# A graph attention layer on one core: the first four steps of the weighted sum, their masks and their scaled rows, rearranged

## The chip, the cores and the metric

The kernel runs on one core of one Trainium2 chip. The metric is the device time of one execution in microseconds (us); the median of several runs is compared. Five engines run their own instruction streams and meet at semaphores: PE (TensorE, matrix products), DVE (VectorE), ACT (ScalarE), POOL (GpSimd) and SP (SyncE, which here only issues DMAs).

## The reference

4096 nodes with 128 features each, a 4096 x 4096 matrix `adj` of zeros and ones, a weight matrix `W` and a vector `a`:

```python
h = inp @ W
a1 = a[:OUT_F, 0]
a2 = a[OUT_F:, 0]
s1 = h @ a1
s2 = h @ a2
e = jax.nn.leaky_relu(s1[:, None] + s2[None, :], negative_slope=ALPHA)
att = jnp.where(adj > 0, e, NEG_INF)
att = jax.nn.softmax(att, axis=1)
h_prime = att @ h
return jax.nn.elu(h_prime)          # then: x = layernorm(x + this)
```

The kernel never builds the exponential of the 4096 x 4096 matrix. With one number per row (`r`) and two per column (`q`, `f`), the exponential of the leaky sum is, up to a factor of the row that the softmax cancels, `f * max(r, q)`. The factor `f` is multiplied into the rows of h (the tiles `y`, whose column 128 holds `f` itself, so that the same product gives the softmax's denominator), and a mask decides by a minimum: `p = min(max(r, q), mask)`, with mask 0 where there is no edge.

## The kernel before

**Tiles.** Output rows are worked in 4 chunks of 1024 (`CHUNKS`, `ROWS`), neighbours in 32 steps of 128 (`STEPS`). A step k of a chunk is one DVE instruction that makes the tile `p` (128 neighbours x 1024 rows, line 552, function `weigh`) and 8 products on PE (line 799, `add_up`), each of 128 rows, summed in PSUM over the 32 steps. A product in 32-bit floats shows as two MATMUL instructions, so a step is 16 of them. Two steps share a unit of `adj` (1 MB of int32), which ACT turns into a bf16 mask (line 412, `mask`): `Relu(OPEN * adj)`, with `OPEN` = 1e27, so an edge opens the minimum wide.

**Rings.** SP loads `adj` into 4 slots, ACT fills 4 mask slots, DVE fills 8 `p` slots; PE uses them in order. Order is by hand: each engine's instructions stand in the order in which its block is written, and each wait is on a semaphore counted by the producer.

**The start.** SP loads x transposed (`xT`, 5 pieces; pieces 3 to 5 are chunks 1 to 3), then slot 0 of `adj` in two halves, then slots 1 to 3. PE makes h and both scores chunk by chunk (line 771); a chunk's products from the third on wait until the chunk two before is copied out of PSUM. Copies of h go to DVE for chunks 0 and 2 (line 516) and to ACT for chunks 1 and 3 (line 386). ACT also sums x (line 380, `sum_of_x`). When the last chunk's scores are there, DVE finds the largest score (lines 524 to 537) with help of PE (line 789), writes `q_bias` and `f_bias`, and ACT makes `r` for the first chunk in three pieces (line 398, `first_rows`: columns 0 to 255, 768 to 1023, 256 to 767), `q` (line 404) and `f` (line 406).

**Steps 0 to 3 of the first chunk.** DVE makes the mask of step 0 (line 545), cuts each piece of `r` down to `CUT` = exp(61) (line 557), and weighs it (line 563); then it makes the mask of step 1 and weighs steps 1 to 3 whole (line 552). POOL scales `y` for steps 0 and 1, then for 2 and 3 (line 296, `make_y`). ACT makes the two masks of steps 2 and 3 (line 437), the second only when DVE has made both masks of steps 0 and 1; SP's loop of further `adj` loads (line 270) starts on what that second mask signals. Then ACT alternates: four tiles of `y` (line 416, `first_y`), a mask, four tiles of `y`, a mask, and so on.

## Time and profile before

| | us |
|---|---|
| median of 3 runs | 256.66 (256.12 to 256.85) |
| the profiled execution's own time | 255.65 |
| its span, first to last instruction | 253.5 |
| PE busy | 244.0 (96% of the span) |
| DVE busy | 211.0 (83%) |
| ACT busy | 146.8 (58%) |
| POOL busy | 35.1 (14%) |
| PE's part of the chain that ended last | 88% (84% on line 799) |

PE's matrix products fill the span; the chain that ended last is the work followed back from the last instruction to whatever released each step. Most of what is not PE in it lies in the first 20 us and in the last 19. The profile's times count from the start of the span; the profiled execution's own time is 2.15 us longer than its span, and the median is 1.01 us above that.

### The profile page before, as it was taken

The numbers are of one execution on the slowest core, as the hardware profiler recorded it, in microseconds if no ns is written. First come the engines' busy times: TensorE is split into PE (matmuls) and PEld (weight loads), VectorE is DVE, ScalarE is ACT, GpSimd is POOL, SyncE is SP. The second block draws the span as 40 slices with busy tenths as digits, with TensorE's granted clock in tenths as the row PEclk, the third lists the DMA queues.
The fourth block names the chain that finished last, engine by engine and source line by source line (L and its number), as shares of the span: only waits on it lengthen the run. The fifth ranks groups of instructions, "written<-read, shape, count | busy, mean of one in ns | idle before, by whom it ended". The sixth has DMA issues, their size and how long they took to land.

```text
span 253.5 us, 5593 instructions
## 1 busy us (share of the span) xinstructions
PE 244.0 (96%) x2136; PEld 239.4 (94%) x2136; DVE 211.0 (83%) x329; ACT 146.8 (58%) x135; POOL 35.1 (14%) x48
## 2 busy tenths in 40 slices
PE   7968999999999999999999999999999999999991
PEld 3948999999999999999999999999999999999991
DVE  1489888984889998997779997997679997998874
ACT  3769999635683863776630863776630863750252
POOL 0040001200003232000003233000002133000252
PEclk9999999999999999999999999999999999999999
DMA  6995999999999699999991299999992199700011
GB/s 211 393 415 226 424 345 408 400 403 416 429 421 421 240 390 419 326 406 421 384 341 72 61 408 419 309 407 427 371 335 81 49 398 374 255 5 3 1 54 32
DMA packets 12290, 75.44 MB, mean 298 GB/s; under 512 B 1376, under 2 KB 2416, under 8 KB 4080
## 3 DMA queue, kind: packets, MB, share of 16 engines
q1 hardware_dynamic: 10944, 69.74, 70.5%
q0 software_dynamic: 1184, 5.26, 5.1%
q8 instruction: 12, 0.20, 0.3%
q10 hardware_dynamic: 144, 0.20, 0.3%
q14 instruction: 6, 0.05, 0.1%
HBM read 73.07 MB, written 2.11 MB: 297 GB/s over the span
## 4 chain that ended last, share of the span: by engine, by line
PE 88%; DVE 5%; issue 2%; DMA 1%; POOL 1%; ACT 1%; DVEq 0%; POOLq 0%
PE ps L799 84%; PE ps L771 3%; DMA weights<-packed 1%; DVE resid L719 1%; POOL rstd L357 1%; DVE p_ring L563 1%; DVE stats L727 1%; DVE part_sum L713 1%; DVE p_ring L552 1%; ACT exp_h L484 0%; DVE r L557 0%; ACT res L493 0%; DVE moments L731 0%; DVE num L707 0%; DVE mask_ring L545 0%
## 5 line engine op out<-in xcount | busy, mean ns | idle before, releaser
L799 PE MATMUL ps<-y,p_ring 128*128 (+1 forms) x1984 | 223.7, 275 | 2.4 <-POOL y L296 1.0
L799 PEld LDWEIGHTS ps<-y,p_ring 128*128 128x128 f32 x1984 | 222.3, 192 | 3.5 <-POOL y L296 1.4
L552 DVE SCALAR_TENSOR_TENSOR p_ring<-r,q,mask_ring 128x1024 f32<-128x1024 f32 x123 | 156.6, 1319 | 21.0 <-PE ps L799 14.4
L412 ACT ACTIVATE mask_ring<-adj_ring 128x2048 bf16<-128x2048 int32 x62 | 117.0, 1905 | 52.2 <-DVE p_ring L552 41.2
L324 POOL TENSOR_TENSOR h_new<-num,scale 128x1024 f32<-128x1024 f32 x3 | 8.4, 2800 | 108.1 <-issue 76.1
L431 ACT ACTIVATE exp_h<-h_new 128x1024 f32<-128x1024 f32 x3 | 3.2, 1058 | 25.4 <-POOL h_new L324 25.4
L610 DVE TENSOR_SCALAR res<-resid,moments,rstd 128x128 f32<-128x128 f32 x25 | 6.8, 341 | 5.4 <-POOL rstd L337 4.7
L479 ACT ACTIVATE open_h<-ps 128x128 f32<-128x128 f32 (+1 forms) x6 | 1.9, 309 | 13.2 <-DVE floored L697 13.2
L416 ACT ACTIVATE y<-y 128x128 f32<-128x128 f32 x28 | 8.8, 386 | 0.0
L799 PE MATMUL ps<-y,xT 128*128 128x129 f32 x64 | 8.1, 275 | 0.0
L337 POOL TENSOR_TENSOR rstd<-var_eps,power 128x8 f32<-128x8 f32 x3 | 7.6, 2549 | 0.3
L771 PEld LDWEIGHTS ps<-weights,xT 128*128 128x128 f32 x64 | 7.3, 191 | 0.3 <-DVE weights L506 0.3
L799 PEld LDWEIGHTS ps<-y,xT 128*128 128x128 f32 x64 | 7.6, 192 | 0.0
L771 PE MATMUL ps<-weights,xT 128*128 128x130 f32 x64 | 7.5, 278 | 0.0
L582 DVE SCALAR_TENSOR_TENSOR num<-h_sum,empty,ps 128x128 f32<-128x128 f32 x24 | 6.6, 337 | 0.0
L380 ACT ACTIVATE x_copy<-xT 128x1024 f32<-128x1024 f32 x4 | 4.2, 1060 | 3.3 <-DMA xT<-x_cols 3.2
L333 POOL TENSOR_SCALAR var_eps<-moments 128x8 f32<-128x8 f32 x3 | 3.5, 1153 | 17.2 <-DVE moments L604 17.2
L493 ACT ACTIVATE res<-resid,shift,rstd 128x128 f32<-128x128 f32 x7 | 3.2, 489 | 3.7 <-POOL shift L361 3.7
L352 POOL TENSOR_SCALAR var_eps<-moments 128x1 f32<-128x1 f32 (+1 forms) x5 | 1.2, 231 | 27.7 <-DVE moments L731 27.5
L600 DVE BATCH_NORM_STATS2 stats<-resid 128x6 f32<-128x128 f32 x24 | 4.9, 276 | 0.0
L552 DVE SCALAR_TENSOR_TENSOR xT<-r,q,mask_ring 128x1024 f32<-128x1024 f32 x4 | 4.9, 1276 | 0.0
L751 PE MATMUL ps<-warm 128*128 128x512 bf16 x7 | 3.1, 618 | 1.2 <-DVE warm L500 1.2
(79 smaller groups left out, 70.5 us busy)
## 6 DMA issues: line engine op xcount, KB each, us to landing
adj_ring<-adj SPq DMA_DIRECT2D x63, 1024.0 KB, 7.5
x_sb<-x_rows POOLq DMA_DIRECT2D x4, 512.0 KB, 11.8
xT<-x_cols SPq DMA_DIRECT2D x3, 512.0 KB, 6.6
r<-r_dram POOLq DMA_DIRECT2D x1, 1536.0 KB, 11.1
out<-res POOLq DMA_DIRECT2D x3, 512.0 KB, 6.5
adj_ring<-adj SPq DMA_DIRECT2D x2, 512.0 KB, 8.5
xT<-x_cols SPq DMA_DIRECT2D x1, 384.0 KB, 4.4
out<-res SPq DMA_DIRECT2D x5, 64.0 KB, 1.6
```

The lines of the kernel that those rows point to most:

```text
L324: nc.gpsimd.tensor_tensor(rows_of(h_new, tiles).rearrange("p (n c) -> p n c", c=P), rows_of(num, tiles).rearrange("p (n c) -> p n c", c=P) ...
L333: nc.gpsimd.tensor_scalar(var_eps[:, t], moments[:, t, 1], EPS, None, ALU.add).then_inc(var_ready, 1)
L337: nc.gpsimd.tensor_tensor(rstd[:, t], var_eps[:, t], power[:, t], ALU.pow).then_inc(rstd_ready, 1)
L380: nc.scalar.activation(x_copy[:], xT[:, c * ROWS:(c + 1) * ROWS], ACT.Identity, accum_out=x_part[:, c:c + 1]).then_inc(xsum_done, 1)
L412: nc.scalar.activation(mask_ring[:, s], adj_ring[:, s], ACT.Relu, scale=OPEN).then_inc(mask_ready, 1)
L416: return nc.scalar.activation(y3[:, t, 0:P], y3[:, t, 0:P], ACT.Copy, scale=column)
L552: nc.vector.scalar_tensor_tensor(p_tile, rows, q_col, m, ALU.max, ALU.min).then_inc(p_ready, 1)
L582: u = nc.vector.scalar_tensor_tensor(num[:, n * P:(n + 1) * P], h_sum[:], empty[:, n:n + 1], a[:, n, 0:P], ALU.mult, ALU.add)
L600: u = nc.vector.bn_stats(stats[:, n], resid[:, n * P:(n + 1) * P])
L610: u = nc.vector.tensor_scalar(res[:, c % 2, cols], resid[:, cols], moments[:, n, 0:1], rstd[:, n:n + 1], ALU.subtract, ALU.mult)
L771: m = nc.tensor.matmul(acc(c)[:, n, 0:HW], xT[:, t * P:(t + 1) * P], w_ext, start=True, stop=True)
L799: m = nc.tensor.matmul(sums_of(c, n)[:, 0:YW], p_of(c, k)[:, n * P:(n + 1) * P], y_tile, start=(first and slot == 0), stop=True, skip_grou ...
```

## The change

Eight edits, all in the first 25 us:

- ACT, not POOL, scales the first four tiles of `y`: tile 0 behind `f`, tile 1 behind the last piece of `r`, tiles 2 and 3 behind the masks of steps 2 and 3.
- `CUT` becomes 2^88, which bf16 holds exactly, and the masks of steps 0 and 1 become `(adj > 0) * CUT`. Their minimum thus cuts too, and `r` is used uncut in steps 0 and 1.
- `r` is cut in step 2, in two halves, for all later use.
- DVE makes the mask of step 0 while PE makes the last chunk of h, and that of step 1 behind `f_bias`.
- DVE weighs steps 1 to 3 in halves of 512 rows; PE waits for each half, and for `y` one tile at a time.
- The copy of h's chunk 2 moves from DVE to ACT; ACT sums chunk 2 of x ahead of its first copy of h.
- ACT makes the second of its first two masks without waiting for DVE's; SP waits for DVE's two masks ahead of its loop.
- Of ACT's alternation, each four tiles of `y` (groups 1 to 3) now follow a mask later.

```diff
+HALVED = 2 * PAIR
-CUT = float(np.exp(np.float64(LIFT + 1.0)))
+CUT = 2.0 ** 88
@@ sync
+            sp.wait_ge(first_mask, PAIR)
             with sp.Fori(1, CHUNKS * TURNS) as turn:
@@ gpsimd
-            def make_y(tiles):
-                nc.gpsimd.tensor_tensor(y3[:, tiles, 0:P], y3[:, tiles, 0:P],
-                                        f[:, tiles].unsqueeze(2).broadcast_to([P, tiles.stop - tiles.start, P]), ALU.mult
-                                        ).then_inc(y_ready, 1)
-            pool.wait_ge(qf_ready, 2)
-            pool.wait_ge(h_copied[0], 1)
-            make_y(slice(0, 2))
-            make_y(slice(2, Y_GROUP))
@@ scalar
             sum_of_x(0)
             sum_of_x(1)
+            sum_of_x(2)
             copy_h(1)
-            sum_of_x(2)
             sum_of_x(3)
+            copy_h(2)
             copy_h(3)
...
+            def scale_y(t):
+                return nc.scalar.activation(y3[:, t, 0:P], y3[:, t, 0:P], ACT.Copy, scale=y3[:, t, P:P + 1])
+            act.wait_ge(qf_ready, 2)
+            act.wait_ge(h_copied[0], 1)
+            scale_y(0).then_inc(y_ready, 1)
             first_rows(1)
             first_rows(2)
+            scale_y(1).then_inc(y_ready, 1)
...
             for k in range(PAIR):
                 act.wait_ge(adj_landed[1], 16)
-                if k == 1:
-                    act.wait_ge(first_mask, PAIR)
                 m = nc.scalar.activation(mask_ring[:, 1, k], adj_ring[:, 1, k], ACT.Relu, scale=OPEN)
...
+            scale_y(2)
+            scale_y(3).then_inc(y_ready, 1)
+            mask(2, 16)
             first_y(1)
-            mask(2, 16)
+            mask(3, 16)
             first_y(2)
-            mask(3, 16)
             first_y(3)
@@ vector
             copy_scores(2)
-            copy_h(2)
...
             nc.vector.tensor_scalar(peak[:], ident, part_max[:, 0:1], None, ALU.mult).then_inc(peak_set, 1)
+            def first_mask_of(k):
+                dve.wait_ge(first_adj[k], 16)
+                nc.vector.tensor_scalar(mask_ring[:, 0, k], adj_ring[:, 0, k], 0.0, CUT, ALU.is_gt, ALU.mult).then_inc(first_mask, 1)
+            first_mask_of(0)
             dve.wait_ge(h_summed, CHUNKS)
...
-            first_mask_of(0)
+            first_mask_of(1)
+            def weigh_piece(k, cols):
+                m = mask_ring[:, k // PAIR, k % PAIR, cols]
+                return nc.vector.scalar_tensor_tensor(p_ring[:, k, cols], r[:, cols], q[:, k:k + 1], m, ALU.max, ALU.min)
+            dve.wait_ge(qf_ready, 1)
+            dve.wait_ge(first_mask, 1)
             for piece, cols in enumerate(R_PIECES):
                 dve.wait_ge(r_raw, piece + 1)
-                nc.vector.tensor_scalar(r[:, cols], r[:, cols], CUT, None, ALU.min).then_inc(r_ready, 1)
...
-                nc.vector.scalar_tensor_tensor(p_ring[:, 0, cols], r[:, cols], q[:, 0:1], mask_ring[:, 0, 0, cols],
-                                               ALU.max, ALU.min).then_inc(p_ready if last else piece_ready, 1)
-            first_mask_of(1)
+                weigh_piece(0, cols).then_inc(p_ready if last else piece_ready, 1)
+            dve.wait_ge(first_mask, 2)
+            for k in range(1, HALVED):
+                if k == PAIR:
+                    dve.wait_ge(second_mask, 1)
+                if k == PAIR + 1:
+                    dve.wait_ge(mask_ready, 2)
+                for half in range(2):
+                    cols = slice(half * HALF, (half + 1) * HALF)
+                    if k == PAIR:
+                        dve.wait_ge(p_ready, PAIR)
+                        nc.vector.tensor_scalar(r[:, cols], r[:, cols], CUT, None, ALU.min).then_inc(r_ready, 1)
+                        dve.wait_ge(r_ready, half + 1)
+                    weigh_piece(k, cols).then_inc(p_ready if half else piece_ready, 1)
@@ tensor
-                    if c == 0 and k == 2:
-                        pe.wait_ge(y_ready, 2)
+                    elif c == 0 and k < HALVED:
+                        pe.wait_ge(y_ready, min(k + 1, 3))
+                        pe.wait_ge(piece_ready, k + 2)
+                        add_up(c, k, range(TILES // 2), y3[:, k, 0:YW], False)
+                        tiles = range(TILES // 2, TILES)
```

Where the instructions stand now. First ACT, from the sum of x's chunk 1 to the masks of steps 2 and 3 (`y<-scores` is `f`, `y<-y` the scaling of a tile of `y`, `y<-ps` a copy of h); before:

```order
L380 ACTIVATE x_copy,x_part<-xT 128x1024 [waits xsum_done,xT_landed2]
L386 COPY y<-ps 128x8x128 [waits scores_copied,h_summed]
L380 ACTIVATE x_copy,x_part<-xT 128x1024 [waits xsum_done,xT_landed3]
L380 ACTIVATE x_copy,x_part<-xT 128x1024 [waits xsum_done,xT_landed4]
L386 COPY y<-ps 128x8x128 [waits scores_copied,h_summed]
L398 ACTIVATE r<-ps,q_bias 128x256 [waits s1_summed,bias_ready]
L404 ACTIVATE q<-scores,q_bias 128x32 [waits scores_copied]
L406 ACTIVATE y<-scores,f_bias 128x32 [waits bias_ready]
L398 ACTIVATE r<-ps,q_bias 128x256 [waits s1_summed]
L398 ACTIVATE r<-ps,q_bias 128x512 [waits s1_summed]
L437 ACTIVATE mask_ring<-adj_ring 128x1024 [waits adj_landed1]
L437 ACTIVATE mask_ring<-adj_ring 128x1024 [waits first_mask,adj_landed1]
```

And after, on the same engine at the same place:

```order
L370 ACTIVATE x_copy,x_part<-xT 128x1024 [waits xsum_done,xT_landed3]
L376 COPY y<-ps 128x8x128 [waits scores_copied,h_summed]
L370 ACTIVATE x_copy,x_part<-xT 128x1024 [waits xsum_done,xT_landed4]
L376 COPY y<-ps 128x8x128 [waits scores_copied,h_summed] x2
L389 ACTIVATE r<-ps,q_bias 128x256 [waits s1_summed,bias_ready]
L395 ACTIVATE q<-scores,q_bias 128x32 [waits scores_copied]
L397 ACTIVATE y<-scores,f_bias 128x32 [waits bias_ready]
L401 ACTIVATE y<-y 128x128 [waits h_copied_even,qf_ready]
L389 ACTIVATE r<-ps,q_bias 128x256 [waits s1_summed]
L389 ACTIVATE r<-ps,q_bias 128x512 [waits s1_summed]
L401 ACTIVATE y<-y 128x128
L431 ACTIVATE mask_ring<-adj_ring 128x1024 [waits adj_landed1] x2
```

The sum that waits for the fourth piece of `xT` has moved ahead of the first copy of h, a third copy and two scalings of `y` have come in, and the second mask has lost its wait for `first_mask`.

DVE, from `f_bias` to step 2; before:

```order
L540 TENSOR_SCALAR f_bias<-top 128x1
L545 TENSOR_SCALAR mask_ring<-adj_ring 128x1024 [waits first_adj0]
L557 TENSOR_SCALAR r<-r 128x256 [waits r_raw]
L563 SCALAR_TENSOR_TENSOR p_ring<-r,q,mask_ring 128x256 [waits r_ready,first_mask,qf_ready]
L557 TENSOR_SCALAR r<-r 128x256 [waits r_raw]
L563 SCALAR_TENSOR_TENSOR p_ring<-r,q,mask_ring 128x256 [waits r_ready]
L557 TENSOR_SCALAR r<-r 128x512 [waits r_raw]
L563 SCALAR_TENSOR_TENSOR p_ring<-r,q,mask_ring 128x512 [waits r_ready]
L545 TENSOR_SCALAR mask_ring<-adj_ring 128x1024 [waits first_adj1]
L552 SCALAR_TENSOR_TENSOR p_ring<-r,q,mask_ring 128x1024 [waits first_mask]
L552 SCALAR_TENSOR_TENSOR p_ring<-r,q,mask_ring 128x1024 [waits second_mask]
```

And after:

```order
L541 TENSOR_SCALAR f_bias<-top 128x1
L525 TENSOR_SCALAR mask_ring<-adj_ring 128x1024 [waits first_adj1]
L555 SCALAR_TENSOR_TENSOR p_ring<-r,q,mask_ring 128x256 [waits r_raw,first_mask,qf_ready]
L555 SCALAR_TENSOR_TENSOR p_ring<-r,q,mask_ring 128x256 [waits r_raw]
L555 SCALAR_TENSOR_TENSOR p_ring<-r,q,mask_ring 128x512 [waits r_raw]
L555 SCALAR_TENSOR_TENSOR p_ring<-r,q,mask_ring 128x512 [waits first_mask]
L555 SCALAR_TENSOR_TENSOR p_ring<-r,q,mask_ring 128x512
L573 TENSOR_SCALAR r<-r 128x512 [waits p_ready,second_mask]
L555 SCALAR_TENSOR_TENSOR p_ring<-r,q,mask_ring 128x512 [waits r_ready]
L573 TENSOR_SCALAR r<-r 128x512 [waits p_ready]
L555 SCALAR_TENSOR_TENSOR p_ring<-r,q,mask_ring 128x512 [waits r_ready]
```

The three cuts have gone from between the pieces of step 0, the mask of step 1 from between steps 0 and 1, and two cuts of 512 have come in front of the halves of step 2.

## Rows read from the trace of the kernel before

**Rows 1.** Chain that ended last, in order of time: start us, us, what.

```profile
20.42 18.13 PE ps L799 x160
...
38.89 195.66 PE ps L799 x1752
```

**Rows 2.** The page, part 5: group, count, busy us, mean ns of one, idle before.

```profile
L799 PE MATMUL ps<-y,p_ring 128*128 (+1 forms) x1984 | 223.7, 275 | 2.4 <-POOL y L296 1.0
```

**Rows 3.** Timeline, 0 to 14 us: start, duration, engine, line, what, idle before.

```profile
5.15 7.53 PE L771 MATMUL ps<-weights,xT 128*128 128x130 f32 x64
...
7.04 1.06 ACT L380 ACTIVATE x_copy<-xT 128x1024 f32<-128x1024 f32 x1 [0.24 <-DMA xT<-x_cols]
...
8.00 0.19 ACT L380 ACTIVATION_READ_ACCUMULATOR x_copy<-xT 128x1 f32 x1
...
9.41 1.01 ACT L386 COPY y<-ps 128x1024 f32<-128x1024 f32 x1 [1.22 <-DVE scores L513]
...
12.72 0.17 DVE L528 TENSOR_REDUCE part_max<-ps 128x1 f32<-128x8 f32 x1
```

**Rows 4.** Timeline of the queue of SP, the first loads.

```profile
2.14 0.43 SPq L262 DMA_DIRECT2D xT<-x_cols  x1
...
3.09 1.32 SPq L264 DMA_DIRECT2D adj_ring<-adj  x2
```

**Rows 5.** DMA issues of the first 5 us: count, size, median us from issue to landing.

```profile
xT<-x_cols SPq DMA_DIRECT2D x3, 512.0 KB, 6.6
adj_ring<-adj SPq DMA_DIRECT2D x2, 512.0 KB, 8.5
```

**Rows 6.** Timeline, 14 to 21 us, all engines.

```profile
14.44 0.68 DVE L545 TENSOR_SCALAR mask_ring<-adj_ring 128x1024 bf16<-128x1024 int32 x1
...
15.09 0.34 ACT L406 ACTIVATE y<-scores,f_bias 128x32 f32<-128x32 f32 x1
...
15.30 1.03 ACT L398 ACTIVATE r<-ps,q_bias 128x256 f32<-128x256 f32 x2
15.46 0.48 DVE L563 SCALAR_TENSOR_TENSOR p_ring<-r,q,mask_ring 128x256 f32<-128x256 f32 x1
15.51 1.54 POOL L296 TENSOR_TENSOR y<-y 128x256 f32<-128x256 f32 x2 [1.38 <-ACT y L406]
...
16.23 1.05 ACT L437 ACTIVATE mask_ring<-adj_ring 128x1024 bf16<-128x1024 int32 x1
...
16.47 0.71 PE L799 MATMUL ps<-y,p_ring 128*128 128x129 f32 x4 [1.01 <-POOL y L296]
16.60 0.72 DVE L563 SCALAR_TENSOR_TENSOR p_ring<-r,q,mask_ring 128x256 f32<-128x256 f32 x1
17.24 0.41 DVE L557 TENSOR_SCALAR r<-r 128x512 f32<-128x512 f32 x1
...
17.69 0.75 DVE L563 SCALAR_TENSOR_TENSOR p_ring<-r,q,mask_ring 128x512 f32<-128x512 f32 x1
...
18.59 1.13 PE L799 MATMUL ps<-y,p_ring 128*128 128x129 f32 x8 [0.50 <-DVE p_ring L563]
19.08 1.29 DVE L552 SCALAR_TENSOR_TENSOR p_ring<-r,q,mask_ring 128x1024 f32<-128x1024 f32 x1
```

**Rows 7.** Timeline of ACT alone, then of DVE alone, 21 to 25 us.

```profile
21.00 0.39 ACT L416 ACTIVATE y<-y 128x128 f32<-128x128 f32 x1
21.29 1.90 ACT L412 ACTIVATE mask_ring<-adj_ring 128x2048 bf16<-128x2048 int32 x1
23.09 1.26 ACT L416 ACTIVATE y<-y 128x128 f32<-128x128 f32 x4
...
23.22 2.48 DVE L552 SCALAR_TENSOR_TENSOR p_ring<-r,q,mask_ring 128x1024 f32<-128x1024 f32 x2 [0.46 <-ACT mask_ring L412]
```

**Rows 8.** Timeline of DVE in the last chunk: a wait for PE, and its last weighing.

```profile
190.79 1.29 DVE L552 SCALAR_TENSOR_TENSOR p_ring<-r,q,mask_ring 128x1024 f32<-128x1024 f32 x1 [0.43 <-PE ps L799]
...
231.87 1.28 DVE L552 SCALAR_TENSOR_TENSOR xT<-r,q,mask_ring 128x1024 f32<-128x1024 f32 x1
```

More of the change, by code:

```diff
@@ L385, in copy_h @@
                 act.wait_ge(scores_copied, c + 1)
-                nc.scalar.copy(y3[:, c * TILES:(c + 1) * TILES, 0:P], acc(c)[:, :, 0:P]).then_inc(h_copied[1], 1)
+                nc.scalar.copy(y3[:, c * TILES:(c + 1) * TILES, 0:P], acc(c)[:, :, 0:P]).then_inc(h_copied[c % 2], 1)
             sum_of_x(0)
             sum_of_x(1)
+            sum_of_x(2)
             copy_h(1)
-            sum_of_x(2)
             sum_of_x(3)
+            copy_h(2)
             copy_h(3)
@@ L412, in mask @@
                 nc.scalar.activation(mask_ring[:, s], adj_ring[:, s], ACT.Relu, scale=OPEN).then_inc(mask_ready, 1)
-            def scale_y(t, column):
-                return nc.scalar.activation(y3[:, t, 0:P], y3[:, t, 0:P], ACT.Copy, scale=column)
             def first_y(group):
@@ L422, in first_y @@
                 for t in range(group * Y_GROUP, (group + 1) * Y_GROUP):
-                    u = scale_y(t, y3[:, t, P:P + 1])
+                    u = scale_y(t)
                 u.then_inc(y_scaled, 1)
@@ L619, in _ @@
                     step = c * STEPS + k
-                    if step == 0:
+                    if step < HALVED:
                         continue
-                    if step == 1:
-                        dve.wait_ge(first_mask, 2)
-                    elif step == PAIR:
-                        dve.wait_ge(second_mask, 1)
-                    elif step == PAIR + 1:
-                        dve.wait_ge(mask_ready, 2)
-                    elif step % PAIR == 0:
+                    if step % PAIR == 0:
                         dve.wait_ge(mask_ready, step // PAIR + 1)
```

7 lines of the change are left out of this document (removed).

## The prediction

> **What bounds the kernel now.** I read the chain of waits first, then the timeline of the start, then the last chunk. The chain shows that PE, once it begins step 1 at 20.42, works to the end of the span without a pause that matters: 160 instructions, a short interlude, 1752 more [rows 1]. 195.66 / 1752 = 0.1117 us an instruction, so a step of 16 takes 1.787 us whatever the others do. Whatever makes PE reach a given step earlier is gained whole, if nothing further on starves it; a faster DVE or ACT alone gains nothing. So the sum is about one number: when PE begins step 4. Now that is 20.42 + 0.10 (the first instruction after a pause costs that much more: four take 0.71 in row 16.47 of [rows 6], where 3 x 0.112 + 0.275 would be 0.61, 0.275 being one instruction with its tail [rows 2]) + 3 x 1.787 = 25.88.
>
> What holds PE until then stands in [rows 6]: POOL's scaling of `y` ends its wait for step 0 at 16.47; step 0's third piece comes at 18.59, behind DVE's cuts and weighings (the same 256 columns take 0.48 us as POOL starts, 0.72 with POOL busy); step 1 comes at 20.42, behind a mask of 0.68 and a whole weighing of 1.29.
>
> **Part by part.**
>
> *ACT's order ahead of `r`: a cost.* The sum of x's chunk 2 now stands ahead of the first copy of h. It needs the fourth piece of `xT`, issued at 2.14 and landed 6.6 later, at 8.74 [rows 4, 5]. The sum takes 1.15 (in [rows 3] from 7.04 to 8.00 + 0.19), so 8.77 to 9.92, and the copy of 1.01 runs from 9.87 to 10.88 instead of 9.41 to 10.42. PE's last chunk of h waits for that copy. Now its 16 instructions are the last of 64 that begin at 5.15 and whose last tail ends at 12.68 [rows 3]; without the tail that is 12.52, so they began at 12.52 - 16 x 0.112 = 10.73; then they begin at about 10.94 and pay the 0.10 of a pause: +0.31. The chain from there (`part_max` at 12.72, the largest score, `q_bias`, `r`, `q`, `f`) moves by the same 0.31, and `f` ends at 15.43 + 0.31 = 15.74. Bounds: 0, if the piece lands before 8.2; 0.45, if the copy starts only after the sum's last write.
>
> The copy of h's chunk 2, 1.01 on ACT behind the sum of chunk 3, ends near 12.9; PE wants it for two short row sums, and the product behind them waits in any case for `part_max`, at 13.03, and what DVE makes of it. So nothing is late by it.
>
> *The masks of steps 0 and 1 leave the path.* DVE, freed of its copy, has reduced the scores of chunks 0 to 2 by about 11.7 (an estimate: chunk 2's products end by 10.73 + 0.16, and three short instructions follow), the first half of `adj`'s slot 0 landed by about 3.09 + 8.5 = 11.6 (8.5 is the median of the two halves [rows 4, 5]), and the mask takes 0.68 [rows 6] until about 12.3; DVE is next wanted at 12.72 + 0.31 = 13.03. The second mask takes 14.75 to 15.43, before `q` is there. No row has the new operations; if they ran at half the rate (1.2 us), the first would still end in time and the second would delay only the first piece, by about 0.2, which the third does not see.
>
> *`y` on ACT.* Tile 0 starts about 0.09 behind `f` and takes 0.39 [rows 7], 15.83 to 16.22, so PE starts at 16.27 (now 16.47). Behind it ACT goes on after 0.29 (four tiles take 1.26 [rows 7]), so the last two pieces of `r`, 1.03 together [rows 6], run from 16.12 to 17.15; now they end at 16.33. This is the price of the move: 0.51 more than the 0.31.
>
> *Step 0 without cuts.* With both masks made, DVE only waits for `r`: the third piece starts at 17.21, takes 0.75 as in row 17.69, ends at 17.96, and PE starts on it 0.15 later, as now (18.44 to 18.59): 18.11 instead of 18.59. Eight instructions hold PE 0.97 (1.13 less the 0.16 tail): step 1 at 19.08.
>
> *Halves, and the cuts in step 2.* A half is 0.75, the next starts 0.08 before its end, as whole weighings do (two take 2.48, one 1.29 [rows 6, 7]). Step 1's halves end at 18.64 and 19.31. Then cut (0.41), half, cut, half, with 0.04 at each wait: step 2's halves at 20.55 and 21.67, step 3's at 22.34 and 23.01, step 4 whole at 24.21. PE wants them at 19.08, 19.97, 20.87, 21.76, 22.65, 23.55 and 24.44. All are in time, the second half of step 2 by only 0.03.
>
> *ACT behind that.* Tile 1 of `y` starts at 17.05; the first mask of steps 2 and 3 at 17.34 (its load had landed by 16.23, where it starts now without waiting), the second, 1.06 long and 0.97 behind the first's start, ends at 19.36; tiles 2 and 3 at 19.95, wanted at 20.87; the mask of unit 2 (1.90) at 21.75, group 1 of `y` (1.26) at 22.91, wanted at 24.44. The mask of unit 3 ends at 24.7 (step 6, wanted at 28.0), that of unit 4 at 29.1, so step 8 is weighed by 30.4, wanted at 31.6: 1.2 to spare, and ACT gains 0.6 a unit on PE from there (1.90 + 1.26 - 0.2 against 3.57). SP's new wait ends at 15.4, long before its loop's first load, which waits for the second mask, so it too goes out a little earlier; only the loop's loads stand behind it.
>
> *The end.* PE's earliness must arrive. DVE's work between chunks in the last chunk is set off by PE's progress (0.43 of waiting for PE at 190.79 [rows 8]) and runs from there to its last weighing, ended at 233.15, so it moves with PE.
>
> **Sum.** Step 4 at 19.08 + 3 x 1.787 = 24.44 instead of 25.88: 1.45 gained, less than the 1.8 that the same changes would give without the later start of h's last chunk. 255.65 - 1.45 = 254.2 for the profiled execution. The median lies 1.01 above that execution, so I take 256.66 - 1.45 = 255.2.
>
> **A rule that speaks against it.** A weighing of 512 takes 0.75 and one of 1024 takes 1.29 [rows 6], so two halves are 0.21 more if none of it overlaps. The Trainium skill, page "VectorE: DVE Perf Modes", section "The TRN2 errata — SBUF-src ops pay a fixed extra latency per instruction", says that each instruction pays such a fixed cost and advises tiles of at least 512 elements. The row agrees that the cost is there; with the rule alone the sum would be that of the first rival, 255.5, with the overlap that whole weighings show it is 255.2.
>
> **Rivals.**
>
> *DVE sets the pace of steps 1 to 4* (the place where that fixed cost would count). If halves do not overlap at all, they end at 18.71, 19.46, 20.7, 21.9, 22.7, 23.4, and step 4, whole, at 24.7: PE begins step 4 at about 24.76, a gain of 1.1, and 255.5. Together with 0.14 for a later copy and 0.1 for a slower first tile of `y`, 0.9: 255.8. For it: the margins of 0.03 and 0.2. Against: whole weighings do overlap.
>
> *The gain is lost at the end.* If DVE's last weighing kept its time, PE, which now takes that tile about 0.6 after it is made (12 steps of 3 row tiles, 72 instructions, end at 234.5, so the last six begin near 233.8), could be at most that much earlier: 256.1. For it: DVE runs without a pause over the last 20 us. Against: the wait for PE at 190.79.
>
> *The waits that `y` inherits* (the slower case). Tiles 2 and 3 of `y` now stand behind ACT's masks, and so behind the load of `adj`'s slot 1; POOL had no such wait. In the trace this load landed by 16.23. If it landed after 17.34 + 0.92 (spare of tile 3), PE's step 2 would wait for it one for one: no gain beyond 18.26 + 1.45 = 19.7, slower by over 0.77 beyond 20.5. At 21 it would be 257.9. For it: only that four megabytes are in flight together. Against: more than 4 us of margin.
>
> **How the numbers follow.** 0.3% of 256.66 is 0.77 us, about what a measurement of this kernel can tell from no change. The forecast, a gain of 1.2 to 1.8, has 0.66; the pace set by DVE, or a larger start cost (0.8 to 1.2), 0.16; the loss at the end or another starving after step 4 (0 to 0.77), 0.14; slower 0.04. So faster 0.82, same 0.14, slower 0.04. The range reaches from a gain of 2.1 (no cost of ACT's order, and 0.3 for the spread of the medians, whose runs lay 0.7 apart) to one of 0.5 (the loss at the end): 254.6 to 256.2.
>
> **What would show it.** Right: PE shows a pause near 10.8, ahead of the last chunk of h; `part_max` at 13.0; PE's step 0 starts near 16.3, its third piece near 18.1, and from there on PE has no pause; ACT no longer waits for DVE between its first masks; POOL has no `y`. Wrong: a pause of PE in step 2 or at step 8; a wait of PE for `y`; `part_max` unmoved (then the cost of ACT's order was imagined) or beyond 13.2; a pause of PE in the last 20 us.

## The result, and the profile after

The changed kernel takes **254.50 us** (median of 4 runs, 253.88 to 254.94) against 256.62 of the kernel before beside it: ratio 0.9909, 95% interval 0.9891 to 0.9927. A second series of the same two kernels gave 254.54 against 256.96, ratio 0.9915 (0.9898 to 0.9933). So it is faster by 2.1 to 2.4 us; 255.2 was predicted, with a range that ended at 254.6. The direction held and the size did not.

The profiled execution of the changed kernel took 254.94 us with a span of 253.1, and ends as before. Its chain of waits (start us, us, what):

```profile
1.68 6.59 DMA xT<-x_cols
8.31 5.64 PE ps L775 x48
...
17.02 1.04 ACT r L389 x2
18.08 0.76 DVE p_ring L555
18.98 19.13 PE ps L803 x168
38.44 195.66 PE ps L803 x1752
```

The last line is that of [rows 1], to the hundredth of a us, 0.45 earlier. The line above it begins eight instructions ahead of step 1, with the four products of step 0's third piece. The first line is new: in this execution the third piece of `xT` landed at 8.27, and PE stood still for it. PE's waits up to 25 us (us in total, times, longest) say the same:

```profile
PE ps L775 <- DMA xT<-x_cols: 1.3, 1, 1.3
...
PE ps L803 <- ACT y L401: 0.4, 1, 0.4
PE ps L803 <- DVE p_ring L555: 0.4, 2, 0.2
```

That 1.3 does not come from the change (in a repeat of the same kernel, a_again below, the piece landed at 6.62), and it is why the two spans, 253.5 and 253.1, must not be subtracted. What can be compared is the stretch from the end of h (the start of PE's last product in row L771 of [rows 3], now L775) to the steps. The timeline of the changed kernel there, answering to [rows 3, 6, 7]:

```profile
9.56 1.06 ACT L370 ACTIVATE x_copy<-xT 128x1024 f32<-128x1024 f32 x1
10.40 0.18 DVE L509 COPY scores<-ps 128x16 f32<-128x16 f32 x1 [2.06 <-PE ps L775]
...
10.66 1.01 ACT L376 COPY y<-ps 128x1024 f32<-128x1024 f32 x1
...
12.62 1.00 ACT L376 COPY y<-ps 128x1024 f32<-128x1024 f32 x1
...
12.81 0.69 DVE L525 TENSOR_SCALAR mask_ring<-adj_ring 128x1024 bf16<-128x1024 int32 x1
...
13.97 0.17 DVE L529 TENSOR_REDUCE part_max<-ps 128x1 f32<-128x8 f32 x1 [0.48 <-PE ps L775]
...
16.34 0.34 ACT L397 ACTIVATE y<-scores,f_bias 128x32 f32<-128x32 f32 x1
16.47 0.48 DVE L555 SCALAR_TENSOR_TENSOR p_ring<-r,q,mask_ring 128x256 f32<-128x256 f32 x1
16.71 0.40 ACT L401 ACTIVATE y<-y 128x128 f32<-128x128 f32 x1
17.02 1.03 ACT L389 ACTIVATE r<-ps,q_bias 128x256 f32<-128x256 f32 x2
...
17.16 0.71 PE L803 MATMUL ps<-y,p_ring 128*128 128x129 f32 x4 [0.45 <-ACT y L401]
17.50 2.65 DVE L555 SCALAR_TENSOR_TENSOR p_ring<-r,q,mask_ring 128x256 f32<-128x256 f32 x4 [0.55 <-ACT r L389]
...
18.98 6.84 PE L803 MATMUL ps<-y,p_ring 128*128 128x129 f32 x58 [0.23 <-DVE p_ring L555]
...
20.27 0.43 DVE L573 TENSOR_SCALAR r<-r 128x512 f32<-128x512 f32 x1
```

The first mask is done at 13.50, before the last chunk's scores are there; no cut stands between the pieces of step 0; and DVE, which had a queue of cuts and weighings in [rows 6], now waits 0.55 for ACT's `r`.

The last product of h starts at 12.41 before and at 13.66 after (read from the single products in the trace). Counted from there (the last column is a_again):

| us after the last product of h | before, measured | predicted (h at 12.72) | after, measured | the changed kernel again |
|---|---|---|---|---|
| `part_max` of the last chunk | 0.31 | 0.31 | 0.31 | 0.31 |
| step 0, first piece on PE | 4.06 | 3.55 | 3.50 | 3.50 |
| step 0, third piece | 6.18 | 5.39 | 5.32 | 5.32 |
| step 1 | 8.01 | 6.36 | 6.29 | 6.28 |
| step 4 | 13.48 | 11.72 | 11.78 | 11.78 |

From step 4 to the end of the span it is 227.62 before and 227.61 after. So all of the span's difference arises ahead of step 4, and the stretch that the prediction summed came out within 0.07 at every station. What was wrong lies outside that stretch.

### The profile page after: what moved, and what is told of

Its sections match the earlier page's. It is cut to its first block, busy times and chain, and to the rows that moved or that the text cites. A ratio compares the mean times of both kernels' runs of the same rounds, so it can differ in the third digit from the quotient of the medians.

```text
span 253.1 us, 5601 instructions
## 1 busy us (share of the span) xinstructions
PE 244.0 (96%) x2136; PEld 239.6 (95%) x2136; DVE 209.6 (83%) x330; ACT 148.7 (59%) x140; POOL 33.9 (13%) x46
## 4 chain that ended last, share of the span: by engine, by line
PE 87%; DVE 4%; DMA 3%; issue 2%; ACT 2%; POOL 1%; SPq 0%; DVEq 0%; POOLq 0%
PE ps L803 85%; DMA xT<-x_cols 3%; PE ps L775 2%; DVE resid L723 1%; POOL rstd L347 1%; DVE stats L731 1%; DVE part_sum L717 1%; ACT exp_h L480 0%; ACT r L389 0%; ACT res L489 0%; DVE moments L735 0%; SPq L263 0%; DVE p_ring L555 0%; DVE num L711 0%; POOL minus_mean L343 0%
## 5 line engine op out<-in xcount | busy, mean ns | idle before, releaser
L548 DVE SCALAR_TENSOR_TENSOR p_ring<-r,q,mask_ring 128x1024 f32<-128x1024 f32 x120 | 152.7, 1320 | 19.6 <-PE ps L803 12.3
L401 ACT ACTIVATE y<-y 128x128 f32<-128x128 f32 x32 | 10.3, 392 | 0.0
L775 PEld LDWEIGHTS ps<-weights,xT 128*128 128x128 f32 x64 | 7.3, 191 | 1.8 <-DMA xT<-x_cols 1.5
L775 PE MATMUL ps<-weights,xT 128*128 128x130 f32 x64 | 7.6, 278 | 1.3 <-DMA xT<-x_cols 1.3
L555 DVE SCALAR_TENSOR_TENSOR p_ring<-r,q,mask_ring 128x512 f32<-128x512 f32 (+1 forms) x9 | 5.9, 689 | 0.8 <-ACT r L389 0.5
L509 DVE COPY scores<-ps 128x16 f32<-128x16 f32 x4 | 0.7, 173 | 5.5 <-PE ps L775 5.5
```

The costliest lines, as they stand in the source:

```text
L401: return nc.scalar.activation(y3[:, t, 0:P], y3[:, t, 0:P], ACT.Copy, scale=y3[:, t, P:P + 1])
L548: nc.vector.scalar_tensor_tensor(p_tile, rows, q_col, m, ALU.max, ALU.min).then_inc(p_ready, 1)
L555: return nc.vector.scalar_tensor_tensor(p_ring[:, k, cols], r[:, cols], q[:, k:k + 1], m, ALU.max, ALU.min)
L775: m = nc.tensor.matmul(acc(c)[:, n, 0:HW], xT[:, t * P:(t + 1) * P], w_ext, start=True, stop=True)
```

## The experiments

All times are medians beside runs of the kernel before on the same chip, and the ratio is to those. "Step 4" is its start, counted from the last product of h in the profiled execution; "outside" is own time less span, the mean of a kernel's runs. The intervals of most variants of the changed kernel overlap that of a_again. Differences of half a us among them therefore rest mainly on step 4, which four profiles (the changed kernel, a_again, g_spwait, m_alt) put at 11.78 each.

| kernel | us | ratio, 95% interval | step 4 | outside |
|---|---|---|---|---|
| before (80 further runs in four series) | 256.6 to 257.0 | 1 | 13.48 | 2.16 to 2.18 |
| b_again: before, unaltered | 257.01 | 1.0011 (0.9994 to 1.0028) | 13.70 | 2.17 |
| a_again: changed, unaltered | 254.54 | 0.9915 (0.9898 to 0.9933) | 11.78 | 1.84 |
| c_order: changed, sums of x as before | 255.09 | 0.9934 (0.9916 to 0.9952) | 12.43 | 1.85 |
| m_back: changed, copy back on DVE | 255.11 | 0.9934 (0.9911 to 0.9958) | 12.29 | 1.98 |
| d_whole: changed, no halves | 254.95 | 0.9929 (0.9909 to 0.9949) | 12.29 | 1.84 |
| h_late: changed, masks and cuts as before | 255.31 | 0.9942 (0.9922 to 0.9962) | 13.97 | 1.85 |
| f_pool: changed, `y` on POOL | 254.42 | 0.9903 (0.9886 to 0.9921) | 11.68 | 1.85 |
| g_spwait: changed, SP's wait moved to ACT | 254.07 | 0.9886 (0.9868 to 0.9905) | 11.78 | 1.80 |
| m_alt: changed, alternation as before | 254.27 | 0.9903 (0.9869 to 0.9936) | 11.78 | 1.84 |
| i_dve: changed, tile 0 of `y` on DVE | 254.10 | 0.9894 (0.9876 to 0.9913) | 11.32 | 2.07 |
| k_best: i_dve, last piece of `r` in two | 254.16 | 0.9906 (0.9882 to 0.9930) | 11.28 | 2.04 |
| l_copy: before, copy of chunk 2 on ACT | 257.50 | 1.0023 (0.9999 to 1.0046) | 14.36 | 2.06 |
| j_yact: before, `y` on ACT | 256.22 | 0.9980 (0.9965 to 0.9995) | 14.27 | 2.20 |
| l_alt: before, later alternation | 256.66 | 1.0006 (0.9985 to 1.0026) | 13.69 | 2.17 |
| j_pe: before, PE's products in two groups | 256.95 | 1.0011 (0.9994 to 1.0028) | 13.76 | 2.19 |
| j_act2: before, two more tiny ACT operations | 256.64 | 1.0003 (0.9986 to 1.0021) | 13.49 | 2.15 |

**The two kernels again.**

> The changed kernel once more, unaltered. Theory L (landing): in its first trace the third piece of xT landed at 8.27, in the trace of before at 7.01; such landings differ from run to run by about 1.2 us, the few runs compared so far drew them unequally, and at equal landing the gain is 1.45 (piece 4 early enough for ACT's order to cost 0.31) to 1.76 (late, no cost). Then more runs give a ratio of 0.993 to 0.9945. Theory S (size): a part of the change is worth more than the sum says whatever lands when. Then the ratio stays near 0.991, a gain of 2.1 to 2.4.

> The kernel before once more, unaltered, ratio 1.000 under both theories (its interval is the noise of the comparison). Theory L: its trace, unless it draws the early landing again, shows the third piece of xT after 7.5, PE waiting for it in h's chunk 1, and all that follows later by the same amount: PE begins step 4 at 25.9 plus that lateness, and its own time is about 256.6. Theory S: landing near 7.0 as before, and step 4 near 25.9.

The ratio of 0.9915 is that of theory S, and the traces do not follow theory L either. In b_again the third piece landed at 7.04, much as in the first profile, and step 4 yet came at 26.83 instead of 25.89, since the last product of h started at 13.13 instead of 12.41 and the stretch was 0.22 longer. The changed kernel's stretch repeats: 11.78 a second time. That of before is 13.70 here, and its first profile lies at the low end of what its like show (13.48 to 13.76). In b_again POOL and DVE meet harder than in [rows 6] (timelines of DVE and POOL):

```profile
16.18 0.94 DVE L563 SCALAR_TENSOR_TENSOR p_ring<-r,q,mask_ring 128x256 f32<-128x256 f32 x1
16.22 1.37 POOL L296 TENSOR_TENSOR y<-y 128x256 f32<-128x256 f32 x2 [1.38 <-ACT y L406]
17.04 0.70 DVE L557 TENSOR_SCALAR r<-r 128x256 f32<-128x256 f32 x1
17.78 0.48 DVE L563 SCALAR_TENSOR_TENSOR p_ring<-r,q,mask_ring 128x256 f32<-128x256 f32 x1
```

The first weighing, from 16.18 with POOL's `y` from 16.22, takes 0.94 where the last line, after POOL's work, takes 0.48. The Trainium skill, page "SBUF — State Buffer", section "Who interferes with whom", says that VectorE and GpSimd share one pair of SBUF ports as an exclusive lock; the two rows agree with that, and j_yact below does. In [rows 6] the same meeting goes the other way: the weighing takes 0.48, and POOL's first operation 0.91 where in b_again it takes 0.62 (read from the single operations). DVE starts 0.04 to 0.05 ahead of POOL in both, so the starts do not show which of them waits. Of five traces of before and its like two have the form of [rows 6] (before and j_act2, 13.48 and 13.49), and three that of b_again (with j_pe and l_alt, 13.69 to 13.76).

**The order of ACT ahead of `r`.** The prediction's cost of 0.31. The edit of c_order:

```diff
             sum_of_x(1)
-            sum_of_x(2)
             copy_h(1)
+            sum_of_x(2)
             sum_of_x(3)
             copy_h(2)
```

> The changed kernel with one edit undone: the sum of x's chunk 2 again stands behind ACT's first copy of h. By my sum 0.31 faster than the changed kernel where the fourth piece of xT lands early (near 8.7, third near 7.0), and no different where the third lands near 8.3, since PE's last chunk of h is then held by the data. Theory L: a mean gain over the changed kernel of 0 to 0.3, and the trace shows no pause of PE ahead of the last chunk of h. Theory S: no difference.

The moved sum is here not a cost but a gain of 0.55 (0.65 in the stretch). The timeline of c_order shows whom the old order makes wait:

```profile
12.37 1.06 ACT L370 ACTIVATE x_copy<-xT 128x1024 f32<-128x1024 f32 x1
13.34 0.19 ACT L370 ACTIVATION_READ_ACCUMULATOR x_copy<-xT 128x1 f32 x1
13.43 1.91 ACT L376 COPY y<-ps 128x1024 f32<-128x1024 f32 x2
...
14.52 0.67 PE L786 MATMUL ps<-xT,wa_wide 128*128 128x256 f32 x2 [1.03 <-issue]
15.03 0.38 PE L793 MATMUL ps<-peak,ones_sq 128*128 128x128 f32 x2
```

With both sums behind the first copy, ACT reaches the copy of chunk 2 at 13.43; PE's row sums wait for it until 14.52, and the product that spreads the largest score (L793) stands behind them in PE's order: 1.50 after `part_max` (13.53 to 15.03), against 0.77 in the changed kernel (13.97 to 14.74). The prediction had looked at this place and said that nothing is late by it; that holds only with the sum moved. The other half of the pair, the copy alone in the kernel before, and the copy alone undone:

```diff
             sum_of_x(3)
+            copy_h(2)
             copy_h(3)
...
             copy_scores(2)
-            copy_h(2)
```

This is l_copy against the kernel before (the semaphore that the copy counts goes with it); m_back is the same lines the other way, against the changed kernel.

> The kernel before, with only the copy of h's chunk 2 moved from DVE to ACT, behind ACT's sum of x's chunk 3. If the time outside the span hangs on what DVE's program holds (with tile 0 of y on DVE it grew by 0.2), own time less span falls from 2.17 to about 1.84; else it stays. Inside the span: the copy comes later on ACT than on DVE (from about 13.0 instead of 11.7), PE's first row sums wait for it, but nothing behind them is late: step 4 at 13.5 to 13.8 after the last product of h, as in the kernel before; time 256.3 with the fall, 256.6 to 256.9 without.

> The changed kernel, with the copy of h's chunk 2 back on DVE, ahead of its first maximum and of the first mask. If the copy's place makes the 0.33 outside the span, own time less span returns to 2.17; else 1.84. Inside the span: the copy (1.21) delays the first mask from 12.0 to about 13.2, so that the largest score of the last chunk comes about 0.3 to 0.5 later on DVE: step 4 12.1 to 12.3 after the last product of h instead of 11.78. Time 254.8 to 255.1, or 255.2 to 255.4 with the return.

l_copy is 0.55 slower by the medians, with an interval that just reaches 1, and its stretch is 0.6 to 0.9 longer, where no loss was expected: the same wait of PE, 1.03 ahead of the row sums. m_back is 0.5 in the stretch behind the changed kernel, since the copy pushes the first mask on DVE (timeline of m_back; the last product of h is at 12.37):

```profile
10.98 1.22 DVE L511 COPY y<-ps 128x1024 f32<-128x1024 f32 x1
...
12.52 0.77 DVE L525 TENSOR_SCALAR mask_ring<-adj_ring 128x1024 bf16<-128x1024 int32 x1
...
13.21 0.15 DVE L529 TENSOR_REDUCE part_max<-ps 128x1 f32<-128x8 f32 x1
```

`part_max` starts 0.84 behind the last product instead of 0.31. So three edits make one: the copy leaves DVE so that the mask fits, and the sum of x moves so that the copy isn't late on ACT.

**Masks and cuts.**

```diff
             nc.vector.tensor_scalar(peak[:], ident, part_max[:, 0:1], None, ALU.mult).then_inc(peak_set, 1)
-            first_mask_of(0)
...
-            first_mask_of(1)
+            first_mask_of(0)
...
                 dve.wait_ge(r_raw, piece + 1)
+                nc.vector.tensor_scalar(r[:, cols], r[:, cols], CUT, None, ALU.min).then_inc(r_ready, 1)
...
                 weigh_piece(0, cols).then_inc(p_ready if last else piece_ready, 1)
+            first_mask_of(1)
...
-                    if k == PAIR:
-                        dve.wait_ge(p_ready, PAIR)
-                        nc.vector.tensor_scalar(r[:, cols], r[:, cols], CUT, None, ALU.min).then_inc(r_ready, 1)
-                        dve.wait_ge(r_ready, half + 1)
```

> The changed kernel with the masks of steps 0 and 1 and the cuts back where they were (mask 0 behind f_bias, a cut ahead of each piece of step 0, mask 1 between steps 0 and 1, no cut in step 2); y on ScalarE and halves stay. The third piece is 0.45 later by its cut, step 1 waits 0.68 for its mask: step 4 is 0.7 to 0.9 later after the last product of h than 11.78, and the time 0.7 to 0.9 longer. Rival (masks hidden anyway): under 0.3. Own time less span: 2.17 if VectorE's order causes the difference, 1.84 if not.

By the ratios it is some 0.8 slower than the changed kernel (0.7 to 0.9 by which of the two series). Its step 1 starts 7.32 after the last product of h instead of 6.28. The rest of its 13.97 is something else; busy time of PE in four stretches (first the sum, then PE's; then the granted clock, DMA share and GB/s):

```profile
12.00:16.00 4.00, 3.02 (x16) 1.00 1.01 426
16.00:18.60 2.60, 1.75 (x12) 1.00 0.98 413
18.60:22.00 3.40, 3.40 (x18) 0.51 0.65 178
22.00:25.00 3.00, 3.00 (x29) 0.99 0.99 401
```

PE had paused several times before 18.6, and then ran 3.4 us at a granted clock of 0.51, about the lower of its two levels (1.2 of 2.4 GHz). From step 1 to step 4 it takes 6.65 where the changed kernel takes 5.49. j_yact's profiled execution has it too (0.59 from 18.6 to 22), which is why its step 4 is late in the table.

**Halves.**

```diff
-                for half in range(2):
-                    cols = slice(half * HALF, (half + 1) * HALF)
+                cols = slice(0, ROWS)
...
-                        add_up(c, k, range(TILES // 2), y3[:, k, 0:YW], False)
-                        tiles = range(TILES // 2, TILES)
```

> The changed kernel with steps 1 to 3 weighed whole and r cut whole in step 2, PE waiting for whole tiles. If the halves are what lets PE run on, each of steps 1 and 2 comes late: from the third piece of step 0 at 18.84 in the first trace of the changed kernel, step 1's tile at 20.03 + 0.05 (PE ready at 19.95), step 2's behind a cut of 0.68 near 22.1 (PE ready near 21.97), with 0.1 for each pause: 0.35 to 0.5 slower than the changed kernel. If DVE's fixed cost eats what halves give (the first rival): equal or faster.

0.41 slower, 0.51 in the stretch, in spite of the fixed cost of an instruction: three halves in a row take 2.08 in the changed kernel (21.85 to 23.93), so each after the first adds 0.67, where one alone takes 0.75. They overlap, as the prediction took from whole weighings. The rule of the Trainium skill that the prediction weighed (page "VectorE: DVE Perf Modes", section "The TRN2 errata — SBUF-src ops pay a fixed extra latency per instruction") is borne out by the 0.75 of one alone beside 1.29 for a whole tile; the row of three does not bear out the time of 255.5 that it would have given. In this one execution the feared hold of h's last chunk did occur: it began 0.13 late.

**The scaling of `y`.** Undone alone in the changed kernel (f_pool), and done alone in the kernel before (j_yact):

```diff
+            make_y(slice(0, 2))
+            make_y(slice(2, Y_GROUP))
...
-            scale_y(0).then_inc(y_ready, 1)
             first_rows(1)
             first_rows(2)
-            scale_y(1).then_inc(y_ready, 1)
...
-            scale_y(2)
-            scale_y(3).then_inc(y_ready, 1)
```

This is f_pool; j_yact is the same lines the other way, in the kernel before.

> The changed kernel with the first four tiles of y scaled by GpSimd again (two instructions), all else as changed. From f's end (16.68 in the first trace of the changed kernel): y for step 0 takes 0.6 to 0.9 on GpSimd instead of 0.40 on ScalarE, but the last piece of r comes 0.45 earlier, and VectorE's pieces pay 0.2 to 0.5 for working beside GpSimd. PE's step 4 then comes between 0.3 earlier and 0.2 later after the last product of h than the 11.78 of the changed kernel; theory: moving y was worth little, the gain lies in masks and halves. Rival: contention costs more than 0.5 and step 4 is over 0.3 later. Beside it: own time less span is 1.84 in all runs of the changed kernel, 2.17 in all of before; if GpSimd's y causes that, it is 2.17 here.

> The kernel before, with only the scaling of y's tiles 0 to 3 moved from GpSimd to ACT (tile 0 behind f, tile 1 behind the last piece of r, tiles 2 and 3 behind the first two masks); cuts, masks and whole weighings stay where they were. Theory that GpSimd slows DVE while both work: the weighing of the first 256 columns falls from 0.72 to 0.94 back to 0.48, the cut behind it from 0.41 to 0.70 to about 0.3, and step 4 comes 13.1 to 13.3 after the last product of h instead of 13.5 to 13.7: 0.3 to 0.5 faster, 256.3. Rival, by the experiment in which GpSimd scaled y again in the changed kernel and nothing was lost: DVE's pieces wait for ACT's r anyway, later by the 0.39 of tile 0, and nothing is gained: 256.6 to 257.0, step 4 at 13.5 to 13.7.

In the kernel before the move is worth 0.4 (ratio 0.9980, interval clear of 1). DVE's rows in j_yact are those of an engine left alone:

```profile
15.81 0.48 DVE L559 SCALAR_TENSOR_TENSOR p_ring<-r,q,mask_ring 128x256 f32<-128x256 f32 x1
16.60 0.29 DVE L553 TENSOR_SCALAR r<-r 128x256 f32<-128x256 f32 x1 [0.30 <-ACT r L387]
16.93 0.48 DVE L559 SCALAR_TENSOR_TENSOR p_ring<-r,q,mask_ring 128x256 f32<-128x256 f32 x1
```

In the changed kernel the same move is worth nothing: f_pool is as fast. DVE's five weighings of steps 0 and 1 take 3.59 there with POOL beside them (15.17 to 18.76), and 3.68 with `y` on ACT (16.47 to 20.15), of which 0.55 is waiting, since the scaling of tile 0 stands ahead of `r` on ACT. What DVE gains from POOL's absence it gives back to ACT's order. Hence i_dve:

```diff
-            scale_y(0).then_inc(y_ready, 1)
             first_rows(1)
             first_rows(2)
...
                 weigh_piece(0, cols).then_inc(p_ready if last else piece_ready, 1)
+                if piece == 0:
+                    nc.vector.tensor_scalar(y3[:, 0, 0:P], y3[:, 0, 0:P], y3[:, 0, P:P + 1], None, ALU.mult).then_inc(y_ready, 1)
```

> The changed kernel with tile 0 of y scaled by VectorE between the first two pieces of step 0, not by ScalarE: 0.3 on VectorE, which waits for r there anyway, and both later pieces of r 0.4 earlier. Step 4 comes 0.3 to 0.45 earlier after the last product of h than 11.78, and the time is 254.1 to 254.2 where the changed kernel has 254.5. Rival: VectorE becomes the pace in steps 1 to 3 (its margin there was 0.03 by my sum, and PE did pause 0.1 in step 2), and the gain is under 0.2.

Its timeline:

```profile
15.53 1.04 ACT L389 ACTIVATE r<-ps,q_bias 128x256 f32<-128x256 f32 x2
15.86 0.28 DVE L566 TENSOR_SCALAR y<-y 128x128 f32<-128x128 f32 x1
16.05 1.31 DVE L555 SCALAR_TENSOR_TENSOR p_ring<-r,q,mask_ring 128x256 f32<-128x256 f32 x2
16.19 1.05 PE L807 MATMUL ps<-y,p_ring 128*128 128x129 f32 x7 [0.49 <-DVE y L566]
```

`r` follows `f` without a gap, DVE's 0.28 falls into what was its wait, and the stretch is 0.46 shorter (11.32). The time shows less of it than the span, as the next question says.

**The time outside the span.** Own time less span is 2.09 to 2.28 in the runs of the kernel before and 1.77 to 1.91 in those of the changed one. The prediction took it to stay. Five edits sought the part that makes it. First g_spwait, against the changed kernel:

```diff
-            sp.wait_ge(first_mask, PAIR)
...
+                if k == 1:
+                    act.wait_ge(first_mask, PAIR)
```

> The changed kernel with the wait for VectorE's two masks back on ScalarE, ahead of its second mask, and none on SyncE. VectorE's second mask ends at 16.4 and ScalarE's second mask starts at 19.2, so nothing waits longer: span unchanged within 0.15. Own time less span: 2.17 if SyncE's extra wait is what shortened it, 1.84 if not.

Then j_pe, against the kernel before:

```diff
...
+                        add_up(c, k, range(TILES // 2), y3[:, k, 0:YW], False)
+                        tiles = range(TILES // 2, TILES)
```

> The kernel before, with only PE's part of the change: its products of steps 1 to 3 stand in two groups of four row tiles each, as in the changed kernel, behind waits that are over when the first group starts. No work of any engine is added, taken away or moved. What it tells: whether the time outside the span (2.17 us for the kernel before, 1.84 for the changed one) follows from how PE's program is laid out. If so, own time less span falls to about 1.84 and the time to about 256.4 to 256.7 at the span of before; if not, it stays at 2.17 and the time is that of before, 256.6 to 257.0. Its trace is also a third one of the unaltered start: from the last product of h to step 4 I expect 13.4 to 13.8, span less start of step 4 at 227.6.

j_act2, against the kernel before:

```diff
+            nc.scalar.activation(table_junk[:, 1:2], eps_col[:], ACT.Exp)
+            nc.scalar.activation(table_junk[:, 2:3], eps_col[:], ACT.Exp)
```

> The kernel before, with two more tiny activations of one column behind the one at ACT's very start; ACT then waits for its first load anyway, so nothing of the start moves. What it tells: whether the time outside the span depends on how many instructions stand in ACT's program (the changed kernel has more of them). If so, own time less span leaves 2.17 (the changed kernel: 1.84); if not, it stays at 2.15 to 2.19, and the time at 256.6 to 257.0.

And l_alt, against the kernel before, of which m_alt is the reverse, against the changed kernel:

```diff
-            first_y(1)
             mask(2, 16)
-            first_y(2)
+            first_y(1)
             mask(3, 16)
+            first_y(2)
             first_y(3)
```

> The kernel before, with only ACT's later alternation changed: each four tiles of y follow a mask later, as in the changed kernel. If the 0.33 outside the span comes from this part, own time less span falls to 1.84; else it stays at 2.17. Inside the span group 1 of y comes later (wanted at step 4): up to 0.8 later start of step 4 is possible, since ACT is busy until about 23 with the mask ahead of it; I expect none to 0.3. Time 256.3 to 257.0.

> The changed kernel, with ACT's alternation back as it was: four tiles of y ahead of each mask. If this part makes the 0.33 outside the span, own time less span returns to 2.17; else 1.84. Inside the span: step 4's y comes earlier, but the mask of steps 4 and 5 comes 1.26 later, at 23.9 instead of 22.6, so that step 4's tile is ready at about 25.2 instead of 24.4 (last product of h at 12.7): step 4 up to 0.8 later, 254.5 to 255.3.

None of these five moves it by more than 0.04. It moves in l_copy (down 0.11), in m_back (up 0.14, or 0.07 without one of its seven runs, which has 2.36), and in i_dve and k_best (up 0.2): in each of them something entered or left DVE's program in the first 17 us. But c_order, d_whole, f_pool and h_late leave it at 1.84, and d_whole and h_late change DVE's program too. So the place of the copy goes with a fifth to two fifths of the 0.33; the rest, and the mechanism, stay open. The profile has no instruction outside the span. Its record of the granted clock runs on behind the last instruction, for 2.39 us in the profile of before and for 2.14 and 2.05 in the two of the changed kernel. That points to the time behind the last instruction, but does not show it. m_alt also corrects an expectation of mine: step 4 isn't late by ACT's old order (11.78), so the later alternation is worth nothing here.

**A version with more.**

Here k_best, against i_dve (the sums and the waits that belong to a fourth piece go with it):

```diff
-R_PIECES = (slice(0, FIRST), slice(ROWS - FIRST, ROWS), slice(FIRST, ROWS - FIRST))
+R_PIECES = (slice(0, FIRST), slice(ROWS - FIRST, ROWS), slice(HALF, ROWS - FIRST), slice(FIRST, HALF))
```

> The changed kernel with two more edits: DVE, not ACT, scales tile 0 of y, between the first two pieces of step 0, and the last piece of r (512 columns) is made and weighed in two pieces of 256, so that PE has something to do while the second is made. If PE's wait for the last pieces of step 0 is what is left at the start, step 4 comes 11.0 to 11.2 after the last product of h (11.32 with the first edit alone, 11.78 in the changed kernel), and the time is 253.7 to 254.0. Rival: the fixed cost of one more instruction on ACT and on DVE (about 0.1 to 0.2 each) takes this back, or PE then waits in step 2, since DVE's halves there come no earlier: 11.3 to 11.5, 254.1 to 254.3. Whether own time less span is 1.84 as in most variants or 2.07 as with the first edit alone decides another 0.2.

The rival's branch: 11.28, and the time no better than i_dve's. Its DVE runs out of lead in step 2:

```profile
19.02 0.75 DVE L556 SCALAR_TENSOR_TENSOR p_ring<-r,q,mask_ring 128x512 f32<-128x512 f32 x1
19.69 0.42 DVE L578 TENSOR_SCALAR r<-r 128x512 f32<-128x512 f32 x1
20.15 2.08 DVE L556 SCALAR_TENSOR_TENSOR p_ring<-r,q,mask_ring 128x512 f32<-128x512 f32 x3
```

PE starts step 1 at 17.94, and its next two steps come 1.98 and 2.03 apart instead of 1.79: DVE's two cuts and its halves set the pace there, so most of the 0.34 that is gained at step 1 is lost again by step 3. No version tried is faster than the changed kernel beyond the intervals; g_spwait and i_dve lie 0.4 below it by their medians, on another chip.

## Why the prediction was right, and why it was wrong

**Right: the number to watch, and the sum to it.** PE has no pause after step 4 in either kernel, DVE's last weighings move with PE, and step 4 to the end is 227.6 in every trace. The stations from the last product of h to step 4 were predicted within 0.07, and the margin of 0.03 in step 2 was indeed the place where PE lost something: its second half there starts 0.03 late and its first instruction takes 0.10 longer, so that step 1 to step 4 takes 5.49 instead of 5.36. Without the cost of ACT's order the sum says 13.48 - 11.72 = 1.76, and 1.70 was measured against the first profile, 1.92 against b_again.

**Wrong: the cost of ACT's order (0.31).** The mechanism is real and the size was that of one rare alignment. The copy of h's chunk 1 is held by the sum ahead of it only if the fourth piece of `xT` lands late against PE. In the profile of before it landed at 8.74 [rows 4, 5], 1.68 after PE began h's second chunk at 7.06 (read from the single products); in the changed kernel's trace it landed 1.22 after (9.53 against 8.31), in its repeat 1.05. Of ten traces with the new order one shows a hold, d_whole, with 1.54 and 0.13 of delay. The first profile was unusual in this: PE began the second chunk early (7.06; 6.86 to 8.31 in all traces), and the fourth piece landed 1.73 behind the third, where 11 of the 18 traces have 1.2 to 1.3. In the row of the timeline after, the sum starts at 9.56, the scores are copied at 10.40 + 0.18, and the copy starts at 10.66. The prediction gave 0 as the lower bound of this term and took the other end from the one trace at hand. And it missed what the order is for: with the copy of chunk 2 on ACT the old order costs 0.55 (c_order).

**Wrong: own time less span stays.** It fell by 0.33, outside everything that the views show, so no view of before could have given it. The prediction carried the 2.15 over without a bound. Its range ended at a gain of 2.1, for no cost of ACT's order and a spread of the medians; this term was not in it. Its cause stays open, as the experiments on it say.

**The account.** The predicted 1.45 with the two terms put right is 1.45 + 0.31 + 0.33 = 2.09. By the stretches as measured it is 1.70 + 0.33 = 2.03 against the first profile, and 1.92 + 0.33 = 2.25 against b_again; by the medians it was 2.12 and 2.42. The second measurement has 0.3 more: the runs of before scatter upward from their first profile (its 255.65 is below all the timed runs beside it). Two things that do it were seen: a harder meeting of POOL and DVE (0.94 for the first weighing, 0.22 of the stretch in b_again), and starts of h that come later or earlier, which strike both kernels. How much of the 0.3 is each was not separated.

**Which edits earned it.** The starts of step 1 after the last product of h line up: 8.01 to 8.33 in five traces of the kernel before and its like; 7.85 with `y` off POOL (j_yact); 7.32 with halves besides, with the copy and the sum moved (h_late); 6.28 with masks and cuts out of the way (the changed kernel). So of some 1.9, masks and cuts bring 1.0, halves with the copy and the sum 0.5, and `y` 0.2 to 0.5. These shares hold for this order of edits only. Halves undone alone in the changed kernel cost 0.23 at step 1 and 0.51 by step 4 (d_whole), and `y` pays only as long as the cuts are there: once they are gone, it may stay on POOL (f_pool, 6.19). The prediction priced the move of `y` at a cost of 0.51 on `r` and let the mask pay for it; it didn't see that the move itself had become needless.

**The rivals.** The pace of DVE in steps 1 to 4 appeared in d_whole and k_best, and in the changed kernel only as the 0.13 of step 2; the gain was not lost at the end; PE never waited for tiles 2 and 3 of `y`.

## What to carry to other kernels

When the end is set by one engine that never pauses again, count every trace from a landmark just ahead of the edit to the first gapless step, not from the start of the span: both numbers then repeat within 0.3 us here while spans scatter by 1. Before a cost is taken from one execution's coincidence of a load and an engine, ask in how many executions it would recur, and widen the range by what lies outside the span. And test edits in pairs: here moving a copy alone costs about 0.6, moving it together with the sum ahead of it pays, and moving `y` pays only while something else is wrong.

## What the runs showed of the hardware

- Own time less span is a property of the program, steady to 0.1 within a kernel, one run of m_back apart, and 2.17 or 1.84 between two that differ by a few instructions in 25 us. The cause is open.
- In some executions PE runs the beginning of h's first chunk at half pace. The same stretch in the profile of before and in b_again (busy time and number of PE's instructions, granted clock, DMA share, GB/s):

```profile
5.50:6.00 0.50, 0.50 (x6) 1.00 1.00 320
...
6.50:7.00 0.50, 0.50 (x7) 1.00 0.93 319
```

```profile
5.50:6.00 0.50, 0.50 (x3) 1.00 1.00 369
...
6.50:7.00 0.50, 0.50 (x7) 1.00 1.05 393
```

Three instructions where there were six; from 6.5 on both run at the same pace. The 1.00 of the first row of b_again is not a reading: the trace's record of the granted clock begins, at 1.00, at 4.06 in the profile of before and at 6.55 in b_again, and the view prints 1.00 for what lies ahead of it. In b_again instructions start 0.22 apart up to 6.52 and 0.11 apart from 6.65 on. So it is in a_again, c_order, g_spwait and m_alt, whose records begin at 6.04 to 6.91, in h's first chunk: the spacing goes from 0.22 to 0.11 at the very instruction during which the record begins. Half the pace ahead of the record fits the lower of the clock's two levels (1.2 of 2.4 GHz). PE's first product starts at 1.2 in all of them; why the clock rises at 4.05 in one execution and at 6.91 in another is not shown. This and the landing of `xT`'s third piece (6.6 to 8.3) move the last product of h between 12.23 and 13.66, and with it the whole kernel; no edit tried here touches it.
- PE pauses ahead of step 1 in every profile. In two of sixteen further ones (h_late and j_yact) some 3.4 us at the lower clock followed (0.51 in h_late). Those two executions have a mean granted clock of 0.987. So have 11 of the 80 runs of the kernel before, which take 257.4 on average where the others take 256.75, and none of the ten of the changed kernel. Whether the 11 had it from the same place is not recorded, and ten runs are too few to call that a gain of the change.
